# A two-layer graph GRU: two diagonals of the adjacency held on chip instead of three, and a ring of nine tiles instead of seven

### What does this kernel compute?

```python
def _ggc(x, adj, W, wih, whh, bih, bhh):
    m = adj @ (x @ W)
    gi = m @ wih.T + bih
    gh = x @ whh.T + bhh
    i_r, i_z, i_n = jnp.split(gi, 3, axis=-1)
    h_r, h_z, h_n = jnp.split(gh, 3, axis=-1)
    r = jax.nn.sigmoid(i_r + h_r)
    z = jax.nn.sigmoid(i_z + h_z)
    n = jnp.tanh(i_n + r * h_n)
    return (1.0 - z) * n + z * x

h = jnp.maximum(_layernorm(x, axis=-1), 0.0)          # x: 8192 x 64
h = jax.nn.relu(_ggc(h, adj, W1, wih1, whh1, bih1, bhh1))
h = jax.nn.relu(_ggc(h, adj, W2, wih2, whh2, bih2, bhh2))
return x + h                                          # adj: 8192 x 8192 float32
```

### What does the change do?

The third diagonal (the 14 tiles (i, i+2)) is no longer held: its tiles pass through the ring for the first layer and once more for the second. The ring has 9 slots. The residual's second half gets a buffer of its own. Which repeated loads fall into which stage (`AGAIN`) is listed anew, and the pieces in which x is loaded and normalised are cut so that column 2 comes first.

```diff
-    RING = 7
-    HOLD = 3
+    RING = 9
+    HOLD = 2
...
-    PIECES = [(3, 4), (4, 6), (6, 9), (9, 13), (13, 16), (0, 3)]
+    PIECES = [(2, 3), (3, 5), (5, 8), (8, 12), (12, 16), (0, 2)]
...
     for t in range(NB + 1):
-        n = [0, 0, 0, 0, 0, 1, 2, 3, 4, 5, 6, 7, 8, 9, 7, 8, 6][t]
+        n = [0, 0, 0, 0, 1, 2, 3, 4, 5, 6, 7, 8, 9, 10, 8, 9, 6][t]
         AGAIN.append(later[at:at + n])
...
-    LAST = [(15, []), (6, [14]), (7, [14]), (14, []), (8, [14]), (9, [14]), (13, []), (0, [14]), (10, [14]), (12, []),
+    LAST = [(15, []), (6, [14]), (7, [14]), (14, []), (8, [14]), (9, [14]), (13, []), (0, [14]), (10, [14]), (12, [14]),
             (1, [14]), (11, [14]), (2, [14]), (3, [14]), (4, [14]), (5, [14])]
...
+        resid_last = sb("resid_last", [P, NB // 2, HB])
...
-        resid_slots = (HOLD * (HOLD + 1) // 2 - 1, HOLD * (HOLD - 1) // 2)
-        resid = [hold[:, s].rearrange("p c (k n) -> p (c k) n", n=HB) for s in resid_slots]
+
+        resid_first = hold[:, hold_slot(NB - 3, NB - 2)].rearrange("p c (k n) -> p (c k) n", n=HB)
+        resid = [resid_first, resid_last[:, :, :]]
...
-            for k, row in enumerate((NB - HOLD - 2, NB - HOLD - 1)):
-                sp.wait_ge(tile_done, number[2, row, row + HOLD - 1])
+            sp.wait_ge(tile_done, number[2, NB - 3, NB - 2])
+            for k in range(2):
                 sp.dma_start(resid[k], x_feat[:, 8 * k:8 * k + 8, :]).then_inc(resid_in[k], 16)
```

### Where does the old version spend its time?

The page is one execution under the profiler, slowest core; times in us unless marked ns, Lnnn a source line. Parts: engine busy times, 40 slices in busy tenths (PEclk is TensorE's granted clock), DMA queues, the critical chain, the costliest instruction groups (busy, mean ns, idle before and its releaser), DMA issues.

```text
span 934.8 us, 14387 instructions
## 1 busy us (share of the span) xinstructions
PE 911.9 (98%) x5876; PEld 418.5 (45%) x5876; DVE 610.4 (65%) x938; ACT 110.8 (12%) x239; POOL 239.8 (26%) x313
## 2 busy tenths in 40 slices
PE   6899999999999999999999999999999999999996
PEld 1223334344443535454453645546455464553332
DVE  5411414265374848585776958879687798886887
ACT  3220100000101010100001010010100101002553
POOL 1200202033141413141432414324143252441100
PEclk9999999999999999999999999999999999999999
DMA  9999999999999999999999999999999999999993
GB/s 361 421 422 421 421 421 421 421 420 422 420 421 421 416 420 399 422 383 423 388 410 418 364 422 388 407 409 363 422 386 408 407 385 389 354 404 422 382 371 124
DMA packets 53634, 371.62 MB, mean 398 GB/s; under 512 B 5952, under 2 KB 8128, under 8 KB 8896
## 3 DMA queue, kind: packets, MB, share of 16 engines
q1 hardware_dynamic: 53568, 370.70, 97.6%
HBM read 368.58 MB, written 2.10 MB: 397 GB/s over the span
## 4 chain that ended last, share of the span: by engine, by line
PE 91%; DMA 7%; DVE 1%; ACT 1%; issue 0%; DVEq 0%; ACTq 0%
PE low L415 35%; PE late L387 25%; PE up L387 21%; DMA ring<-adj_tiles 6%; PE late L438 5%; PE hr_ps L464 1%; PE hr_ps L461 1%; PE iz_ps L461 1%; PE up L461 1%; PE hr_ps L482 1%; PE up L464 0%; DMA hs<-x_tok 0%; PE hr_ps L476 0%; PE iz_ps L488 0%; ACT L588 0%
## 5 line engine op out<-in xcount | busy, mean ns | idle before, releaser
L387 PE MATMUL up<-ring,y 128*64 128x512 f32 x728 | 171.4, 607 | 12.6 <-DVE y L754 8.1
L387 PE MATMUL late<-ring,y 128*64 128x512 f32 x728 | 168.1, 596 | 0.8 <-DVE acc L660 0.8
L660 DVE TENSOR_TENSOR acc<-late,acc 128x512 f32<-128x512 f32 x135 | 92.7, 687 | 104.7 <-PE late L387 54.1
L415 PE MATMUL low<-ring,terms 128*64 128x256 f32 x864 | 157.5, 379 | 0.0
L346 POOL TENSOR_TENSOR terms<-y 128x256 f32<-128x256 f32 x108 | 92.5, 856 | 190.6 <-PE low L415 189.5
L671 DVE TENSOR_TENSOR sums<-ring 128x512 f32<-128x512 f32 x108 | 113.6, 1052 | 36.3 <-PE low L415 22.2
L415 PE MATMUL low<-ring,y 128*64 128x256 f32 x864 | 111.6, 379 | 0.0
L415 PE MATMUL low<-sums,y 128*64 128x256 f32 x864 | 111.6, 379 | 0.0
L415 PEld LDWEIGHTS low<-ring,terms 128*64 128x64 f32 x864 | 90.2, 137 | 46.7
L415 PE MATMUL low<-sums,terms 128*64 128x256 f32 x432 | 110.9, 379 | 0.0
L387 PEld LDWEIGHTS up<-ring,y 128*64 128x64 f32 x728 | 49.8, 138 | 107.6 <-issue 88.9
(11 more groups left out here) (114 smaller groups left out, 647.5 us busy)
## 6 DMA issues: line engine op xcount, KB each, us to landing
ring<-adj_tiles SPq DMA_DIRECT2D x302, 1024.0 KB, 12.0
hold<-adj_tiles SPq DMA_DIRECT2D x45, 1024.0 KB, 12.8
hold<-x_feat SPq DMA_DIRECT2D x2, 1024.0 KB, 11.9
out_feat<-hold SPq DMA_DIRECT2D x16, 128.0 KB, 5.4
hs<-x_tok SPq DMA_DIRECT2D x3, 384.0 KB, 14.1
cst<-consts SPq DMA_DIRECT2D x1, 518.0 KB, 6.8
hs<-x_tok SPq DMA_DIRECT2D x1, 512.0 KB, 11.7
hs<-x_tok SPq DMA_DIRECT2D x1, 256.0 KB, 5.7
```

Source lines behind the costliest of these rows:

```text
L387: last = pe.matmul(acc[half, :], st[:, c, cols], tile[:, c, :], start=first and c < 2, stop=True, skip_group_check=True)
L415: return pe.matmul(low[bank][half, part], st, moving, start=first, stop=True, skip_group_check=True)
L660: dve.tensor_tensor(acc2[:, row, :], late[g % 2][:, :], acc2[:, row, :], ALU.add).then_inc(late_added, 1)
```

### What were the times without the change?

| what | us |
|---|---|
| median of 3 runs | 936.88 (936.68 to 937.49) |
| the profiled execution | 936.61 |
| its span in the trace | 934.8 |
| PE busy | 911.9 |
| DVE busy | 610.4 |
| POOL busy | 239.8 |
| ACT busy | 110.8 |

### Did it help?

The edit cost 1.2% of the run time.

| what | before | after |
|---|---|---|
| median of 4 runs, us | 937.18 (936.68 to 937.81) | 949.02 (947.74 to 949.43) |
| the profiled execution, us | 936.61 | 948.64 |
| its span in the trace, us | 934.8 | 946.8 |

The ratio is 1.0125, with a 95% interval of 1.0111 to 1.0139. The change makes the kernel 11.8 us slower.

The account below looks back on a forecast made before the run. The prediction took loads to bound the early stages and TensorE to set the end. To the kernel before it added 5.6 us of load lateness and half a microsecond for VectorE, giving 943.0 us, 8 times in 10 between 939.0 and 949.0.

Parts of the forecast that it names:

- Both streams nearly level, loads the limit in the first stages, TensorE later: Whole kernel before the change: a tile lands every 2.49 us, three products take 5.15 us; loads bind up to tile 63, stage 3.
- Later loads are free: Behind stage 9: a stage's TensorE work again exceeds its load time, so the loads added there bring no further delay.
- the delay stops growing behind stage 9: Sixth tiles: lateness of 1.4 us in stage 5, 4.5 in stage 7, 5.6 in stage 9, then constant to the end.
- TensorE's work unchanged, one product fewer ahead of a stage's sixth tile: Due products shrink from three to two with TensorE's work kept, so TensorE reaches a stage's sixth tile 1.72 us earlier.
- The longer ring brings nothing: Ring of load slots: more slots help only where the ring was full, and there TensorE was the limit anyway.
- The lateness of the loads in stage 9: Stage 9's sixth tile, number 177: lands at 452.3 us where TensorE would want it at 446.7, 5.6 us late.
- the rule: Load stream: landings counted from tile 43 at 118.64 us, one every 2.49 us; puts tile 172 of stage 9 at 439.8.
- VectorE was priced at half a microsecond: Double tiles: their sums on VectorE now come closer to the landing, which adds half a microsecond to the time.

### Why the prediction had the loads' mechanism right and the loss too small

The change lost 11.8 us (949.02 against 937.18 us; ratio 1.0125, interval 1.0111 to 1.0139). Of the 14 tiles of the third diagonal that it loads a second time, six start the loss, those of stages 4 to 9. Without these six loads the kernel took 937.00 us, without all 14 it took 937.06, both level with the kernel before (937.24 and 937.19 beside them). No run has the six without the other eight. The loss has two parts, which one run separates. VectorE forms sums of a tile's quarters for tiles that serve both layers (double tiles), and it adds finished products out of PSUM, the memory TensorE writes them to; with all loads kept and the sums moved behind the addition that TensorE needs, the kernel took 945.12 us. So 945.12 - 937.24 = 7.9 us come from the loads themselves, and 949.02 - 945.12 = 3.9 us from the order of VectorE's work.

The forecast of 943.0 us followed TensorE's sixth tile of each stage, just before the second products of held tiles, against the landing of that tile's load.

- **Both streams nearly level, loads the limit in the first stages, TensorE later: right.** Before the change TensorE's chain showed its last wait for a load at 118 us. After that the loads had a small lead: the sixth tile landed 2.0 us before TensorE came to it in stage 5 (256.44 against 258.39 us) and 3.8 us in stage 9 (444.65 against 448.46 us). This is where added loads hurt.
- **Later loads are free: right; the delay stops growing behind stage 9: only for the loads.** The reason given was that a stage's products then take longer than its loads. With the eight later loads alone the time did not move. But in the changed kernel TensorE was 8.3 us late at stage 9's sixth tile and 12.0 us late from stage 12 on; what was added in between came through VectorE, 3.0 us in stage 9 and 0.6 us in stage 11.
- **TensorE's work unchanged, one product fewer ahead of a stage's sixth tile: right.** TensorE still makes 5,876 matmuls, and with the loads gone the new order took the time of the old.
- **The longer ring brings nothing: borne out as far as the runs go.** With 7 slots instead of 9 the changed kernel took 950.21 us (948.30 to 950.47), which cannot be told from 949.02.
- **The lateness of the loads in stage 9, forecast as 5.6 us, was too small.** It is the time by which the stage's sixth tile, load number 177, lands after TensorE could take it. That tile was to land at 452.3 us and landed at 454.90. The forecast counted from load number 43 at 2.49 us a load; TensorE started that tile 0.4 us later than before, and over the next 134 loads the stream fell 2.2 us behind the rule. By the landing times, most loads came 2.48 to 2.49 us after the one before, but two of them (at 247.16 and 410.18 us) after 3.80 and 4.01 us, and the ones behind them made up little of it. So a mean rate taken from GB/s was good for the bytes and too good for the landings. The change is not the reason: with the 14 loads taken away, load number 172, which the same rule put at 439.8 us, landed at 442.33. The term came out at 8.3 us in the trace, and at 7.9 us in the time of the run with VectorE's sums moved.
- **The step that failed most: VectorE was priced at half a microsecond, for double tiles that wait for their own sums; it cost 3.9 us by another wait, which the forecast put at nothing.** The wait that it named did occur, once, for 0.52 us at 422.07 us. TensorE still had to wait for the load of stage 9's sixth tile after that, so this wait added nothing that can be seen. What cost time is that VectorE works its list in order, and the sums of the next double tile stood ahead of the addition of the tile in hand. As long as tiles lay in the ring early, VectorE was through with the sums when the addition fell due. With tiles landing just in time it stood at the ring (5.02 us in stage 9), and TensorE stopped for 2.78 us in front of the second product of a held tile, whose data had been on chip all along, because the PSUM buffer it needed had not been emptied. The loads gain a lead while TensorE stops so, but behind stage 9 that lead was no longer needed, and the time stayed lost.

Both misses have the same sign. From the forecast of 943.0 us to 949.02 us 2.3 us are missing in the loads (7.9 - 5.6), 3.4 us in VectorE's order (3.9 - 0.5), and 0.3 us is the kernel before, 937.18 us beside the change where the forecast had started from 936.88; the range ended at 949.0.

### What carries over to other kernels?

Where loads and compute run level, price an added load by where it falls: count landings against the point where the engine wants the tile, stage by stage; here only the stages without a lead paid. Then go through the in-order lists of the other engines and ask what each of them does while it stands at a tile that now lands late; whatever lies behind that wait stops too, even if its own data is there. If loads must be repeated, put them where the lead is (here the 8 of stage 10 and later were free once the six before them were gone), and put operations that free a buffer ahead of those that wait for a load.

### What did the runs show of the hardware that was not expected?

- Between 240 and 700 us, at some 421 GB/s, about one load in 60 landed 1.3 to 1.6 us later than the 2.49 us rhythm (at 247.16, 410.18, 553.37 and 696.63 us in the changed kernel), and the later ones made up little of the shift. No run here shows the cause.
- One of VectorE's sums, 128 x 512 floats with both inputs in SBUF, took 0.68 us alone and 1.22 us while a GpSimd operation of 1.26 us ran beside it (464.06 and 458.01 us in the timeline); the GpSimd operation took 0.73 us at 456.32 us, while VectorE stood. The page "SBUF — State Buffer" of the Trainium skill, in its section "Summary: rules for kernel authors", says that of a VectorE operation with two SBUF inputs and a GpSimd operation that reads SBUF the second to issue is blocked until the first is done; these lengths agree with that, though no run took GpSimd's operation away.
- TensorE's busy time rose from 911.9 to 916.3 us with the same 5,876 matmuls, and its idle time from 22.9 to 30.5 us (span less busy time), so idle time shows only 7.6 of the 12.0 us by which the span grew. The page "Perfetto Trace Analysis" of the Trainium skill, section "Identifying the Most-Contended Engine", warns that matmul busy time is no good measure of how close a kernel is to its limit; the trace agrees in so far as busy time rose without more work, and the count of matmuls in a stretch told more (2,406 against 2,504 in 360 us).
